# Attention inside an adaLN block: exponentials two query tiles ahead, softmax scale folded into W_Q and b_Q

## The chip, the cores and the metric

The kernel runs on one core of one Trainium2 chip. The metric is device time in microseconds of one execution. TensorE (PE) multiplies matrices into PSUM, VectorE (DVE) and ScalarE (ACT) read PSUM and SBUF, GpSimd (POOL) reads SBUF only, and SyncE (SP) issues the transfers. Each engine works through its own queue in order and waits on semaphores that the others raise.

## The reference

The input x has 2 batches of 1024 tokens with 256 channels. A small condition vector yields shifts, scales and gates. What matters here is the attention over 16 heads of width 128:

```
h = layernorm(x) * (1 + ca) + sa
q, k, v = h @ W_Q + b_Q, h @ W_K + b_K, h @ W_V + b_V      # per head
scores = q k^T / sqrt(128);  scores = where(causal, scores, -1e5)
attn = softmax(scores);      z = attn @ v
out = sum over heads z @ W_O + b_O
x = x + ga * out
```

A second layernorm and a mixture of 8 experts (top 2) with its own gate follow.

## The kernel before, in words

Three blocks follow each other: `prepare` (condition, first layernorm, weights of the first pair of heads), `attend` (attention) and `experts`. An engine enters a block only when all have left the one before.

`attend` loops over 8 pairs of heads. The first and the last pair are written out, the six between are a loop. A pair has 4 units (batch 0 head 0, batch 0 head 1, batch 1 head 0, batch 1 head 1), and a unit 8 query tiles of 128 rows, q = 0 to 7. Tile q has (q+1)*128 key columns, since the mask is causal. All four compute engines run the same list of steps (u, q), given by `schedule` (L594); what each does in a step is written out by hand, and that order is its queue.

For one query tile the work is a chain over the engines:

- TensorE, `score` (L821): three products of high and low parts into one of two score tiles, `s_tiles[q % 2]` in PSUM. It waits until the exponential of tile q-2 has read that tile.
- DVE, `maximum` (L1085): adds the mask to the diagonal 128 columns and takes their maximum in one operation (L1091), the maximum of the rest of the row (L1094), and forms minus the scaled larger one (L1098).
- ACT, `exponential` (L981): exp(SCALE * s - SCALE * max) from PSUM into `probs`, with the row sum (L987). There are four slots for probs, so it also waits for `half_lo` of tile q-4.
- DVE, `invert` (L1101): the reciprocal of the row sum.
- POOL, `half_hi` (L680): probs times the reciprocal, as fp16 high half. DVE, `half_lo` (L1132): the low half.
- SP: two transposing transfers per tile into `pT`. TensorE, `attend_values` (L874): z from pT and the values, in bank c = 0 (tiles 0 to 3) or c = 1 (tiles 4 to 7).

In step q TensorE makes the scores of tile q+2, DVE the maximum of tile q+2 and the reciprocal of q+1, ACT the exponential of q+1, POOL `half_hi` of q+1, and DVE ends its step with `half_lo` of q.

Between these lie the pieces of the lists PIECES_EVEN and PIECES_ODD (L38 to L42), at fixed steps: in odd units values at 0, 1, 6, 7, in even units the output projection (wo) at 0, 1, 6, 7; in both the projections of the next unit (proj: q and k) at 2, 3, 6, 7; z bank 1 of the unit before at 4 and z bank 0 of this one at 5. proj, values and wo alternate between two PSUM banks, `p_bank`; TensorE waits in `bank_free` (L578) until the piece before in that bank has been taken out. Taking out is ACT's first copy (hi, L996, L1012, or a plain copy, L1001, L1017), and for proj and z also DVE's lo part (L1122, L1145), which waits for ACT's. On ACT and DVE, z is taken one step later than TensorE makes it. In ACT's step the exponential stands ahead of the pieces; in DVE's, maximum and reciprocal ahead of the pieces, and `half_lo` behind them:

```
# ACT                                    # DVE
exponential(*after(i, u, q, 1))          maximum(*after(i, u, q, AHEAD))
                                         invert(*after(i, u, q, 1))
TAKE[what](bank_of(n, k), ...)           TAKE[what](bank_of(n, k), ...)
                                         half_lo(i, u, q)
```

POOL also splits the weights of the next pair into high and low parts (W_V at step 0 of unit 2, W_Q and W_K at step 0 of unit 3), and DVE bounds the size of the next pair's values at step 2 of unit 2 (`bound`, L1106, a chain of small operations, L255 to L263). In `prepare` ACT makes the high parts of the first weights (L344) as soon as they have landed, POOL the low parts (L336) after its two powers (L332).

Of the kernel before, what the change touches and what calls it, by code (L numbers as in the profile page):

```python
# [5 lines left out]
P = 128  # L6
# [4 lines left out]
QT = SEQ // P  # L11
# [254 lines left out]
def prepare(nc, sb, sem, g):  # L266
# [6 lines left out]
    with ExitStack() as scope:  # L273
# [23 lines left out]
        ones_ready, wv_squared, bound_in, norm_psum = (sem(n) for n in ("ones_ready", "wv_squared", "bound_in", "first_norm_psum"))  # L297
        chain = sem("prep_chain")
# [5 lines left out]
        with nc.Block() as block:  # L304
# [16 lines left out]
            def _(pool):  # L321
# [7 lines left out]
                for half in range(2):  # L329
                    t = slice(HT * half, HT * (half + 1))  # L330
                    pool.wait_ge(var_ready, half + 1)
                    pool.tensor_tensor(rstd[:, t], var[:, t], power[:, t], ALU.pow).then_inc(guess_ready, 1)  # L332
                for kind in range(3):
# [5 lines left out]
            def _(act):  # L339
                act.wait_ge(cond_in, 16)  # L340
                nc.scalar.activation(cexp[:, :, :], condT[:, :, :], ACT.Exp, scale=-1.0).then_inc(c_exp, 1)
                for kind in range(3):
                    act.wait_ge(w_in[kind], 16)
                    nc.scalar.activation(w_qkv[0][:, kind, :, :].rearrange("p c n -> p (c n)"), raw[:, part(kind)],  # L344
                                         ACT.Copy).then_inc(whi_ready, 1)
# [55 lines left out]
            def _(dve):  # L401
# [61 lines left out]
                dve.wait_ge(bias_in, 16)  # L463
                bound_values(nc, v, link, g, norm_bank[:, 0:2 * DH], 0)
# [6 lines left out]
def attend(nc, sb, sem, g):  # L471
# [11 lines left out]
    with ExitStack() as scope:  # L483
# [3 lines left out]
        def split(name, shape):  # L487
# [17 lines left out]
        m_diag, m_rest, neg_max, row_sum, inv_sum, inv_scaled = (  # L505
            sbl(n, [P, SLOTS]) for n in ("m_diag", "m_rest", "neg_max", "row_sum", "inv_sum", "inv_scaled"))
# [10 lines left out]
                 "raw_qkv_in", "raw_o_in", "mask_zero", "mask_ready", "w_hi", "w_split",  # L517
                 "scores", "partial_max", "max_ready", "exp_done", "inv_ready", "inv_scaled",
# [106 lines left out]
        with nc.Block() as block:  # L625
# [52 lines left out]
            def _(pool):  # L678
# [47 lines left out]
                def pair(i, first, last):  # L726
                    for u, q, _, _, more in schedule(first, last):
# [4 lines left out]
                        if (u, q) == (2, 0) and not last:  # L732

                            wait_apart(pool, pool_spare, (S["raw_qkv_in"], 16 * (i + 1)), (S["v_psum"], v_to(i, 1, 3)))
                            split_weights(raw_qkv[:, 2, :], w_of(2), wsplit_to(i, 1))
                        if (u, q) == (3, 0) and not last:
                            for kind in range(2):
# [241 lines left out]
            def _(act):  # L979
                act_spare = (S["mask_ready"], [act.alloc_register(f"act_until_{n}") for n in range(2)])  # L980
                def exponential(i, u, q):  # L981
# [6 lines left out]
                                         scale=SCALE, accum_out=row_sum[:, s:s + 1]).then_inc(S["exp_done"], 1)  # L988
# [52 lines left out]
                def pair(i, first, last):  # L1041
                    for u, q, pieces, _, more in schedule(first, last):
                        if more:
                            exponential(*after(i, u, q, 1))
# [22 lines left out]
                exponential(0, 0, 0)  # L1067
# [13 lines left out]
            def _(dve):  # L1081
                dve_spare = (S["mask_ready"], [dve.alloc_register(f"dve_until_{n}") for n in range(2)])
                v = nc.vector

                def maximum(i, u, q):  # L1085
                    s = q % SLOTS
                    t = s_tiles[q % 2]
                    n = tiles_to(i, u, q)
                    wait_apart(dve, dve_spare, (S["scores"], n))
                    diag = t[:, q * P:(q + 1) * P]  # L1090
                    v.tensor_tensor_reduce(out=diag, in0=diag, in1=mask[:, :], scale=1.0, scalar=-3e38, op0=ALU.add,  # L1091
                                           op1=ALU.max, accum_out=m_diag[:, s:s + 1]).then_inc(S["partial_max"], 1)
                    if q:
                        v.tensor_reduce(out=m_rest[:, s:s + 1], in_=t[:, 0:q * P], axis=AX.X,  # L1094
                                        op=ALU.max).then_inc(S["partial_max"], 1)
                    wait(dve, S["partial_max"], (2 * QT - 1) * UNITS * i + (2 * QT - 1) * u + 2 * q + 1)
                    other = m_rest if q else m_diag
                    v.tensor_scalar(neg_max[:, s:s + 1], m_diag[:, s:s + 1], other[:, s:s + 1], -SCALE,  # L1098
                                    ALU.max, ALU.mult).then_inc(S["max_ready"], 1)
# [628 lines left out]
```

## Time and profile before

| | us |
|---|---|
| median of 3 runs | 1035.39 (1034.97 to 1035.54) |
| the profiled execution | 1034.97 |
| its span, first to last instruction | 1033.2 |

| engine | busy us | share of the span |
|---|---|---|
| PE (matmul) | 936.6 | 91% |
| DVE | 809.6 | 78% |
| POOL | 658.8 | 64% |
| ACT | 481.6 | 47% |

The mean granted TensorE clock is 0.974 of full speed. The attention part covers some 850 us of the span (exponentials run from 35.7 to 883.0 us), the experts follow. Busy time of an engine is time in which one of its instructions ran; the name behind an arrow is what ended a wait.

### The profile page before, as it was taken

The numbers are of one execution on the slowest core, as the hardware profiler recorded it, in microseconds if no ns is written. First come the engines' busy times: TensorE is split into PE (matmuls) and PEld (weight loads), VectorE is DVE, ScalarE is ACT, GpSimd is POOL, SyncE is SP. The second block draws the span as 40 slices with busy tenths as digits, with TensorE's granted clock in tenths as the row PEclk, the third lists the DMA queues.
The fourth block names the chain that finished last, engine by engine and source line by source line (L and its number), as shares of the span: only waits on it lengthen the run. The fifth ranks groups of instructions, "written<-read, shape, count | busy, mean of one in ns | idle before, by whom it ended". The sixth has DMA issues, their size and how long they took to land. (4 is left out here: it accounts for less than half of the span.)

```text
span 1033.2 us, 20161 instructions
## 1 busy us (share of the span) xinstructions
PE 936.6 (91%) x5441; PEld 739.0 (72%) x5441; DVE 809.6 (78%) x2114; ACT 481.6 (47%) x953; POOL 658.8 (64%) x851
## 2 busy tenths in 40 slices
PE   5889898989999999999999999999999995888997
PEld 5677676767777677777777777777777674667886
DVE  7588786887788778877887788778879978677666
ACT  2465454544554455445554454445544443233432
POOL 2468675766676767676767676767676776244534
PEclk9899999999999999999999999999999997798999
DMA  5255455555544454445544554455445572420001
GB/s 174 58 89 96 89 132 89 95 91 97 127 93 90 91 129 96 89 87 128 101 84 87 128 101 85 89 128 99 87 86 102 133 134 55 77 72 1 22 21 41
DMA packets 322102, 94.80 MB, mean 92 GB/s; under 512 B 312433, under 2 KB 318705, under 8 KB 321905
## 3 DMA queue, kind: packets, MB, share of 16 engines
q1 hardware_dynamic: 322032, 94.08, 44.1%
q14 instruction: 51, 0.41, 0.1%
q8 instruction: 19, 0.31, 0.1%
HBM read 16.42 MB, written 2.10 MB: 18 GB/s over the span
## 5 line engine op out<-in xcount | busy, mean ns | idle before, releaser
L685 POOL TENSOR_SCALAR halves<-probs,inv_sum 128x128 f16<-128x128 f32 (+7 forms) x256 | 222.8, 870 | 256.2 <-issue 171.4
L1137 DVE SCALAR_TENSOR_TENSOR halves<-probs,inv_scaled,halves 128x128 f16<-128x128 f32 (+7 forms) x256 | 264.5, 1033 | 45.3 <-POOL inv_scaled L687 45.0
L987 ACT ACTIVATE probs<-s_tile,neg_max 128x128 f32<-128x128 f32 (+7 forms) x256 | 188.9, 738 | 200.1 <-DVE neg_max L1098 199.3
L1094 DVE TENSOR_REDUCE m_rest<-s_tile 128x1 f32<-128x128 f32 (+6 forms) x224 | 153.1, 684 | 0.0
L814 PE MATMUL s_tile<-k_hi,q_hi 128*128 128x512 f32 (+3 forms) x384 | 139.5, 363 | 13.7 <-ACT probs L987 13.2
L814 PE MATMUL z_bank<-pT,v_hi 128*128 128x512 f16 (+3 forms) x384 | 127.2, 331 | 23.1 <-DMA pT<-halves 22.0
L815 PE MATMUL s_tile<-k_lo,q_hi 128*128 128x512 f32 (+3 forms) x384 | 134.2, 349 | 0.0
L816 PE MATMUL s_tile<-k_hi,q_lo 128*128 128x512 f32 (+3 forms) x384 | 133.5, 348 | 0.0
L815 PE MATMUL z_bank<-pT,v_hi 128*128 128x512 f16 (+3 forms) x384 | 126.7, 330 | 0.0
L816 PE MATMUL z_bank<-pT,v_lo 128*128 128x512 f16 (+3 forms) x384 | 123.3, 330 | 0.0
L814 PE MATMUL p_bank<-h_hi,w_qkv_hi 128*128 128x512 f32 x256 | 104.2, 407 | 15.0 <-POOL w_qkv_lo L718 10.0
L1091 DVE CUSTOM_DVE_ANT_0 s_tile<-s_tile,mask 128x128 f32<-128x128 f32 x256 | 74.6, 291 | 53.9 <-PE s_tile L816 52.5
L815 PE MATMUL p_bank<-h_lo,w_qkv_hi 128*128 128x512 f32 x256 | 101.5, 397 | 0.0
L816 PE MATMUL p_bank<-h_hi,w_qkv_lo 128*128 128x512 f32 x256 | 100.9, 394 | 0.0
L814 PEld LDWEIGHTS s_tile<-k_hi,q_hi 128*128 128x128 f32 x384 | 73.6, 192 | 31.5 <-ACT probs L987 21.8
L695 POOL TENSOR_TENSOR acc<-acc,projected 128x512 f32<-128x512 f32 x60 | 92.8, 1546 | 0.0
L814 PEld LDWEIGHTS z_bank<-pT,v_hi 128*128 128x128 f16 x384 | 37.8, 98 | 67.5 <-issue 40.4
L814 PE MATMUL p_bank<-w_o_hi,z_hi 128*128 128x256 f32 x256 | 77.5, 303 | 9.1 <-DVE z_lo L1145 4.7
L687 POOL TENSOR_SCALAR inv_scaled<-inv_sum 128x1 f32<-128x1 f32 x256 | 84.9, 332 | 0.0
L703 POOL TENSOR_TENSOR v_lo<-x_first,v_hi 128x512 f16<-128x512 f32 x64 | 78.1, 1220 | 5.5
L815 PEld LDWEIGHTS s_tile<-k_lo,q_hi 128*128 128x128 f32 x384 | 73.9, 193 | 8.5
L816 PEld LDWEIGHTS s_tile<-k_hi,q_lo 128*128 128x128 f32 x384 | 73.4, 191 | 8.5
(228 smaller groups left out, 2264.2 us busy)
## 6 DMA issues: line engine op xcount, KB each, us to landing
pT<-halves SPq DMA_TRANSPOSE x512, 2.6
raw<-in_wqkv SPq DMA_DIRECT2D x7, 768.0 KB, 4.9
raw<-in_wo SPq DMA_DIRECT2D x8, 256.0 KB, 2.9
out<-acc SPq DMA_DIRECT2D x3, 512.0 KB, 3.0
acc<-in_x SPq DMA_DIRECT2D x2, 512.0 KB, 4.9
wm<-in_wmod SPq DMA_DIRECT2D x1, 1024.0 KB, 9.0
acc<-in_x SPq DMA_DIRECT2D x1, 1024.0 KB, 11.2
raw<-in_wa SPq DMA_DIRECT2D x1, 1024.0 KB, 5.3
```

What stands on the lines that cost most here:

```text
L685: pool.tensor_scalar(halves[s][:, 0, 0:q + 1, :], probs[s][:, 0:(q + 1) * P].rearrange("p (k n) -> p k n", n=P), inv_sum[:, s:s + 1], P_SC ...
L687: pool.tensor_scalar(inv_scaled[:, s:s + 1], inv_sum[:, s:s + 1], P_SCALE, None, ALU.mult).then_inc(S["inv_scaled"], 1)
L695: pool.tensor_tensor(dst, dst, projected[k % 2][:, :], ALU.add).then_inc(S["wo_added"], 1)
L703: pool.tensor_tensor(lo, v_out[k % 2], hi, ALU.subtract).then_inc(S["v_lo"], 1)
L814: mm(dst, a[0], b[0], start=start, stop=False)
L815: mm(dst, a[0], b[1], start=False, stop=False)
L816: return mm(dst, a[1], b[0], start=False, stop=stop)
L987: nc.scalar.activation(probs[s][:, 0:w], s_tiles[q % 2][:, 0:w], ACT.Exp, bias=neg_max[:, s:s + 1], scale=SCALE, accum_out=row_sum[:, s:s ...
L1091: v.tensor_tensor_reduce(out=diag, in0=diag, in1=mask[:, :], scale=1.0, scalar=-3e38, op0=ALU.add, op1=ALU.max, accum_out=m_diag[:, s:s + ...
L1094: v.tensor_reduce(out=m_rest[:, s:s + 1], in_=t[:, 0:q * P], axis=AX.X, op=ALU.max).then_inc(S["partial_max"], 1)
L1137: v.scalar_tensor_tensor(out=halves[s][:, 1, 0:q + 1, :], in0=probs[s][:, 0:(q + 1) * P].rearrange("p (k n) -> p k n", n=P), scalar=inv_sc ...
```

## The change

The exponential moves one step earlier on ACT: in step q it is now that of tile q+2, still ahead of the pieces. The scale 1/sqrt(128) leaves the exponential and the maximum: POOL multiplies W_Q of each pair by it in place (in `prepare` for the first pair, and at step 0 of unit 2 for the next one), and DVE multiplies b_Q once. The mask is added by an operation of its own (`mask_diagonal`), and one reduce over the whole row gives the negated maximum. On DVE the reciprocal of tile q+1 moves between the two.

```diff
@@ prepare, POOL
+                pool.wait_ge(w_in[0], 16)
+                pool.tensor_scalar(raw[:, part(0)], raw[:, part(0)], SCALE, 1.0, ALU.mult, ALU.mult).then_inc(wq_scaled, 1)
                 for kind in range(3):
@@ prepare, ACT
                 for kind in range(3):
                     act.wait_ge(w_in[kind], 16)
+                    if kind == 0:
+                        act.wait_ge(wq_scaled, 1)
@@ prepare, DVE
                 dve.wait_ge(bias_in, 16)
+                v.tensor_scalar(biases[:, 0, :], biases[:, 0, :], SCALE, None, ALU.mult)
@@ attend, POOL, step 0 of unit 2
                             split_weights(raw_qkv[:, 2, :], w_of(2), wsplit_to(i, 1))
+                            pool.tensor_scalar(raw_qkv[:, 0, :], raw_qkv[:, 0, :], SCALE, 1.0, ALU.mult, ALU.mult).then_inc(S["wq_scaled_in"], 1)
                         if (u, q) == (3, 0) and not last:
+                            wait(pool, S["wq_scaled_in"], i + 1)
@@ attend, ACT
                     nc.scalar.activation(probs[s][:, 0:w], s_tiles[q % 2][:, 0:w], ACT.Exp, bias=neg_max[:, s:s + 1],
-                                         scale=SCALE, accum_out=row_sum[:, s:s + 1]).then_inc(S["exp_done"], 1)
+                                         accum_out=row_sum[:, s:s + 1]).then_inc(S["exp_done"], 1)
@@ attend, ACT, pair
-                    for u, q, pieces, _, more in schedule(first, last):
-                        if more:
-                            exponential(*after(i, u, q, 1))
+                    for u, q, pieces, ahead, _ in schedule(first, last):
+                        if ahead:
+                            exponential(*after(i, u, q, AHEAD))
@@ attend, ACT, ahead of the first pair
-                exponential(0, 0, 0)
+                for q in range(AHEAD):
+                    exponential(0, 0, q)
@@ attend, DVE
+                def mask_diagonal(i, u, q):
+                    wait_apart(dve, dve_spare, (S["scores"], tiles_to(i, u, q)))
+                    diag = s_tiles[q % 2][:, q * P:(q + 1) * P]
+                    v.tensor_tensor(diag, diag, mask[:, :], ALU.add).then_inc(S["masked"], 1)
+
                 def maximum(i, u, q):
                     s = q % SLOTS
-                    t = s_tiles[q % 2]
-                    n = tiles_to(i, u, q)
-                    wait_apart(dve, dve_spare, (S["scores"], n))
-                    diag = t[:, q * P:(q + 1) * P]
-                    v.tensor_tensor_reduce(out=diag, in0=diag, in1=mask[:, :], scale=1.0, scalar=-3e38, op0=ALU.add,
-                                           op1=ALU.max, accum_out=m_diag[:, s:s + 1]).then_inc(S["partial_max"], 1)
-                    if q:
-                        v.tensor_reduce(out=m_rest[:, s:s + 1], in_=t[:, 0:q * P], axis=AX.X,
-                                        op=ALU.max).then_inc(S["partial_max"], 1)
-                    wait(dve, S["partial_max"], (2 * QT - 1) * UNITS * i + (2 * QT - 1) * u + 2 * q + 1)
-                    other = m_rest if q else m_diag
-                    v.tensor_scalar(neg_max[:, s:s + 1], m_diag[:, s:s + 1], other[:, s:s + 1], -SCALE,
-                                    ALU.max, ALU.mult).then_inc(S["max_ready"], 1)
+                    wait(dve, S["masked"], tiles_to(i, u, q))
+                    v.tensor_reduce(out=neg_max[:, s:s + 1], in_=s_tiles[q % 2][:, 0:(q + 1) * P], axis=AX.X,
+                                    op=ALU.max, negate=True).then_inc(S["max_ready"], 1)
@@ attend, DVE, pair
                         if ahead:
-                            maximum(*after(i, u, q, AHEAD))
+                            mask_diagonal(*after(i, u, q, AHEAD))
                         if more:
                             invert(*after(i, u, q, 1))
+                        if ahead:
+                            maximum(*after(i, u, q, AHEAD))
```

## Rows read from the trace of the kernel before

**Rows 1.** Busy time by stretch: window, its length, busy us (instructions), PEclk, DMA share, GB/s.
```profile
353.00:458.00 105.00, 99.38 (x584) 76.87 (x583) 84.08 (x219) 52.36 (x106) 73.29 (x97) 1.00 0.50 101
```
**Rows 2.** Timeline, SP: start, duration, engine, line, operation, tiles, count.
```profile
360.76 0.34 SPq L636 DMA_DIRECT2D raw<-in_wo  x1
...
465.14 0.34 SPq L636 DMA_DIRECT2D raw<-in_wo  x1
```
**Rows 3.** Waits: engine, line, releaser, total us, times, longest.
```profile
ACT probs L987 <- DVE neg_max L1098: 199.3, 129, 4.7
...
PE z_bank L814 <- DMA pT<-halves: 22.0, 14, 3.2
...
PE s_tile L814 <- ACT probs L987: 13.2, 12, 3.0
```
**Rows 4.** Timeline, PE, end of unit 1 and beginning of unit 2.
```profile
399.44 0.39 PE L814 MATMUL z_bank<-pT,v_hi 128*128 128x512 f16 x1
...
404.65 0.40 PE L814 MATMUL p_bank<-h_hi,w_qkv_hi 128*128 128x512 f32 x1
...
408.60 0.38 PE L814 MATMUL p_bank<-w_o_hi,z_hi 128*128 128x256 f32 x1 [0.30 <-DVE q_lo L1122]
...
413.24 0.44 PE L814 MATMUL p_bank<-h_hi,w_qkv_hi 128*128 128x512 f32 x1
...
422.90 0.50 PE L814 MATMUL s_tile<-k_hi,q_hi 128*128 128x512 f32 x1
```
**Rows 5.** Timeline, ACT, the same stretch.
```profile
398.68 0.68 ACT L1012 ACTIVATE z_hi<-z_bank,biases 128x512 fp32r<-128x512 f32 x1
401.33 1.12 ACT L987 ACTIVATE probs<-s_tile,neg_max 128x1024 f32<-128x1024 f32 x1 [1.98 <-DVE neg_max L1098]
...
404.56 0.69 ACT L996 ACTIVATE k_hi<-p_bank,biases 128x512 fp32r<-128x512 f32 x1 [0.70 <-PE p_bank L816]
405.14 0.36 ACT L987 ACTIVATE probs<-s_tile,neg_max 128x128 f32<-128x128 f32 x1
```
**Rows 6.** Timeline, DVE, the same stretch.
```profile
399.75 0.30 DVE L1091 CUSTOM_DVE_ANT_0 s_tile<-s_tile,mask 128x128 f32<-128x128 f32 x1 [1.25 <-PE s_tile L816]
...
405.28 0.75 DVE L1122 SCALAR_TENSOR_TENSOR k_lo<-p_bank,biases,k_hi 128x512 fp32r<-128x512 f32 x1 [0.66 <-ACT k_hi L996]
```
**Rows 7.** Groups by form, DVE, 353 to 458: count, busy us, mean ns, idle before.
```profile
L1137 DVE SCALAR_TENSOR_TENSOR halves<-probs,inv_scaled,halves 128x896 f16<-128x896 f32 x4 | 4.6, 1142 | 0.0
...
L1094 DVE TENSOR_REDUCE m_rest<-s_tile 128x1 f32<-128x896 f32 x4 | 4.3, 1086 | 0.0
```
**Rows 8.** Timeline, DVE, step 2 of unit 2.
```profile
416.54 0.42 DVE L255 TENSOR_REDUCE size_of<-z_bank 128x1 f32<-128x256 f32 x1
...
420.00 0.62 DVE L1137 SCALAR_TENSOR_TENSOR halves<-probs,inv_scaled,halves 128x384 f16<-128x384 f32 x1
```
**Rows 9.** DMA issues: count, median us from issue to landing.
```profile
pT<-halves SPq DMA_TRANSPOSE x512, 2.6
```
**Rows 10.** The page's costliest groups, POOL: busy us, mean ns, idle before.
```profile
L685 POOL TENSOR_SCALAR halves<-probs,inv_sum 128x128 f16<-128x128 f32 (+7 forms) x256 | 222.8, 870 | 256.2 <-issue 171.4
```
**Rows 11.** Timeline, POOL, beginning of unit 2.
```profile
408.47 1.66 POOL L701 CAST v_hi<-x_first 128x512 f16<-128x512 f32 x1
```
**Rows 12.** Timeline of the prologue.
```profile
9.33 1.88 ACT L344 ACTIVATE w_qkv_hi<-raw 128x512 fp32r<-128x512 f32 x3 [6.71 <-DMA raw<-in_wqkv]
...
13.29 1.02 POOL L332 TENSOR_TENSOR rstd<-var,power 128x4 f32<-128x4 f32 x1 [5.42 <-DVE var L433]
...
22.09 0.60 ACT L358 ACTIVATE gates<-z_bank 128x512 f32<-128x512 f32 x1 [1.13 <-PE z_bank L396]
...
25.80 0.15 DVE L414 COPY mod<-p_bank 128x4 f32<-128x4 f32 x1
```
**Rows 13.** Timeline, PE, unit 0 of pair 1.
```profile
164.02 0.58 PE L814 MATMUL z_bank<-pT,v_hi 128*128 128x512 f16 x1 [3.24 <-DMA pT<-halves]
```
**Rows 14.** Busy time by stretch, behind that wait.
```profile
164.80:168.00 3.20, 3.20 (x19) 2.18 (x18) 0.33 (x2) 0.61 (x1) 0.00 (x0) 0.68 0.57 113
```

More of the change, by code:

```diff
@@ L297, in prepare @@
         ones_ready, wv_squared, bound_in, norm_psum = (sem(n) for n in ("ones_ready", "wv_squared", "bound_in", "first_norm_psum"))
+        wq_scaled = sem("wq_scaled")
         chain = sem("prep_chain")
@@ L504, in attend @@
         mask = sbl("mask", [P, P])
-        m_diag, m_rest, neg_max, row_sum, inv_sum, inv_scaled = (
-            sbl(n, [P, SLOTS]) for n in ("m_diag", "m_rest", "neg_max", "row_sum", "inv_sum", "inv_scaled"))
+        neg_max, row_sum, inv_sum, inv_scaled = (
+            sbl(n, [P, SLOTS]) for n in ("neg_max", "row_sum", "inv_sum", "inv_scaled"))
         x_first, xn_first = g["x_first"], g["xn_first"]
@@ L516, in attend @@
                  "gates_ready", "weighed", "res_ready", "var2_ready", "guess2", "xn2_ready", "h2_T", "h2_full", "h2_lo", "squared",
-                 "raw_qkv_in", "raw_o_in", "mask_zero", "mask_ready", "w_hi", "w_split",
-                 "scores", "partial_max", "max_ready", "exp_done", "inv_ready", "inv_scaled",
+                 "raw_qkv_in", "raw_o_in", "mask_zero", "mask_ready", "w_hi", "w_split", "wq_scaled_in",
+                 "scores", "masked", "max_ready", "exp_done", "inv_ready", "inv_scaled",
                  "half_hi", "half_lo", "wv_squares", "norm_psum", "v_bound", "bound_chain", "z_psum", "z_hi", "z_lo",
@@ L1254, in _ @@
                 for q in range(AHEAD):
+                    mask_diagonal(0, 0, q)
                     maximum(0, 0, q)
```

## The prediction, made before the changed kernel was run

> **What bounds the kernel now.** I read the busy time by stretches first. In a middle pair of heads TensorE is busy 99.4 of 105 us at full clock; DVE 84, POOL 73, ACT 52 [rows 1]. So TensorE sets the pace, and a pair can win 5.6 us at most. A pair lasts 104.4 us (the load of W_O is issued at 360.76 and for the next pair at 465.14 [rows 2]; four units of 26.1), and there are eight.
>
> Second, the waits. TensorE waited 13.2 us in all for an exponential to free a score tile and 22.0 for transposed halves. ACT waited 199.3 us for a row maximum, the largest wait of the profile, and it cost little: ACT has time, and in the order of before nothing urgent stands behind the waiting exponential [rows 3].
>
> Third, the timeline around the end of a unit (unit 1 of pair 3), engine by engine, because the change swaps orders there. Call "step q" what each engine issues for query tile q; 0', 1' are tiles of the next unit. TensorE in steps 5, 6, 7: score 7, z bank 0 (399.44), score 0', values 2, projection 2, score 1', projection 3 (404.65), values 3, score 2', and the next unit's first piece at 408.60. The p banks alternate, and each piece from 404.65 on needs the bank emptied one to two pieces earlier [rows 4]. ACT at the same time: z_hi at 398.68, exponential 7 at 401.33 (after 1.98 us of waiting), then z_hi and values, k_hi 404.56, exponential 0' at 405.14 [rows 5]. DVE: mask and maximum of tile 7 from 399.75, k_lo at 405.28 after waiting 0.66 for k_hi [rows 6]. DVE serves in each step: maximum of q+2, inverse, the lo parts of the step's banks (each behind ACT's hi part), half_lo(q). ACT does exponential q+1 first, whose maximum DVE made a step earlier. So ACT's hi parts hang on nothing DVE does in the same step.
>
> **The change part by part.**
>
> 1. *Exponential two tiles ahead.* ACT's step q now begins with exponential q+2, whose maximum DVE makes in its own step q. Behind it in ACT's queue are the step's hi parts, behind those, on DVE, the lo parts, behind them half_lo(q), and behind that the next step's mask. So each step with a lo part (2, 3, 5, 6, 7) becomes one serial chain DVE, ACT, ACT, DVE, DVE. I price it from the rows, with t=0 at the mask of tile 7, which waits for TensorE's score as before:
> - Durations: a DVE operation grows 133 ns per 128 columns (reduce of 256 columns 0.42, of 896 1.086), so the reduce over 1024 is 1.22 [rows 7, 8]; half_lo of 896 is 1.14, of 768 1.01 by the same slope, and its successor starts about 0.08 before its end [rows 7]. The exponential is 1.12 for 1024 and 0.36 for 128, thus 0.47 for 256; hi parts 0.68, lo parts 0.65 until the next starts, done after 0.75 [rows 5, 6]. Handing over costs 0.03 (k_hi ends 405.25, k_lo starts 405.28), to TensorE about 0.13.
> - Step 5: mask 0.32, reduce 1.22, exponential at 1.57, z_hi at 2.69, z_lo at 3.40, half_lo(5) at 4.05. Step 6: mask of 0' at 4.98, exponential 5.62, z_hi 5.98, values 6.63, done 7.32, k_hi 7.25, k_lo 7.97, half_lo(6) 8.62. Step 7: mask of 1' at 9.68, exponential 10.45, q_hi 10.92, q_lo 11.64, done 12.38.
> - TensorE: projection 3 can start when values 2 has left its bank, 7.32+0.13 = 7.45; before it was 404.65-399.75 = 4.90. The next unit's first piece starts at 12.5; before 408.60-399.75 = 8.85. That is 3.65 us more per unit, as idle TensorE (2.6, then about 1).
> - From the first piece to the next score 7: TensorE 408.60 to 422.90 and 1.48 for the score itself, 15.8, and 0.3 until the mask, 16.1 [rows 4]. DVE's chain beside it: step 2 starts 4.95 in (413.24-408.60+0.3); steps 2, 3, 4 by the same prices are 3.9, 4.3 and 2.2, end 15.3. TensorE still sets this stretch, barely.
> - A unit is then 12.5+16.1 = 28.6, four are 114.4 against 104.4.
> - Unit 2 also holds the bound of the values on DVE, from 416.54 to the next half_lo at 420.00: 3.45 us [rows 8]. Before it lay beside TensorE's work; now it is in the chain: 15.3+3.45, with 0.6 for POOL (part 3), is 19.4 against 16.1, +3.3. half_lo(3) comes as much later and its transposes land 2.6 after that [rows 9], which z bank 0 of unit 2 waits for, beside DVE's delay.
> - A pair: 117.7, +13.3. Eight pairs: +106.
> - What goes: TensorE's wait for exponentials (13.2 in all). It lies inside the 104.4, so it is counted already: I compare whole pairs.
>
> 2. *Mask and maximum.* Gone: the masked reduce (0.30) and the small operation that forms the negated maximum, with its wait. New: a plain addition of 128 columns on PSUM, which no row shows. Below it stands nothing (0); above, the lo part of 512 columns with two inputs, 0.75 [rows 6]. I take 0.29, like the masked reduce of 0.30 of the same tile, which it is nearest to. The reduce runs over 128 columns more (+0.13). On DVE this about cancels, and it is in the chain above. The inverse moves ahead of the maximum, so POOL can start half_hi 0.4 to 1.2 earlier. That wins nothing while the end of the unit is late. If the mask cost 0.75, three of them in 12.5 give +1.4 a unit, +43; if nothing, -27.
>
> 3. *Scaling W_Q on POOL.* 512 columns once per pair in step 0 of unit 2; POOL's scaled copy of halves takes 0.87 in the mean (576 columns) [rows 10]. Upper bound: the cast of 512 columns at 408.47 took 1.66 [rows 11]. POOL is busy from there until half_hi of tile 1, for which DVE waits, so it counts; less the 0.4 of the earlier inverse, it is 0.5 to 1.3; I used 0.6. By the Trainium skill (SBUF — State Buffer, "Who interferes with whom"), a DVE instruction with two SBUF inputs and a GpSimd instruction that reads SBUF exclude each other for a whole instruction. The 1.66 lies beside a half_lo, which has two such inputs, so the trace agrees; by that rule the scaling would be at its upper bound whenever it starts behind a half_lo, +0.7 a pair, 1149 in all.
>
> 4. *Prologue.* POOL scales W_Q only after both of its powers, the second at 13.29 for 1.02; ACT's weight copies, now at 9.33, wait for that: 14.3+0.87, about 15.2. Everything behind them on ACT moves 5.9, the last gate copy from 22.7 to 28.6. DVE ended at 25.95 anyway [rows 12], so +2.6. Bounds: 0 (TensorE's and ACT's later work shrinks into idle time) and 5.9.
>
> 5. The scaling of b_Q (one small DVE operation in the prologue) is hidden by ACT's later end. The exponential without a scale costs the same.
>
> Sum: 106+2.6 = +109 on the profiled execution's 1034.97 (span 1033.2 and 1.8 around it; the median of runs is 0.4 above): **1143 us**.
>
> **The rivals.**
> - *Faster, 1020.* The serial chain doesn't form because ACT's hi parts would wait for TensorE anyway; then the exponential's wait goes (13.2), the weights come 0.4 a pair earlier (3), and the prologue takes 2.6: 1035-13-3+2.6 = 1021. It decides if hi parts start later than maximum and exponential in each step. For it: in steps 2 and 3 TensorE's piece takes 1.4 and the new chain only 0.6 more. Against it: at 398.68 z_hi ran 2.65 us before the maximum of tile 7 was done [rows 5, 6], so in step 5 it must move.
> - *No change, about 1035.* Steps 5 to 7 lose less than 1 us a unit and the removed waits pay for it. It needs k_lo's path to have 3 us of slack; DVE waited 0.66 for k_hi and TensorE 0.3 for q_lo, so there is hardly any.
> - *Half of it, 1045 to 1095.* The chain forms in step 5 only (z_hi, z_lo: +1.6 a unit, 32 units, 51: 1089), and DVE recovers in step 6 because its waits for ACT fall together.
> - *The clock falls too, 1195.* TensorE was idle for 3.24 us until 164.02, and from 164.8 to 168.0 the granted clock averaged 0.68, so part of that stretch ran at 1.2 GHz, the lower of the two levels [rows 13, 14]. The new idle time is 2.6 and 1 us per unit. One fall a unit in the stretch that TensorE bounds costs 1.7 us: 31 times, +53. The Trainium skill (TensorE: Matmul & The Clock Gate, "What's actually happening") says that the throttled clock is the default and that how busy TensorE has been of late releases it; by that, a TensorE that works most of each unit would keep its clock, and the sum would stay at 1143.
>
> **How the numbers follow.** Forecast 0.74; clock 0.05; half 0.09; no change 0.04; faster 0.08. The range takes the mask at 0.75 above (1186), and below the forecast with POOL contention, bound and mask all at their low ends and a part of the half case: 1095. Slower by over 0.2% 0.88, within 0.2% 0.04, faster 0.08; 0.2% is about what a measurement tells from no change.
>
> **What would show it.** Right: middle pairs of 115 to 119 us; TensorE waiting for ACT's values copy and DVE's k_lo or q_lo for 2 to 3 us at the end of each unit; z_hi directly behind the 1024-wide exponential; no wait for exponentials on TensorE; prologue's first matmul of the pairs near 28.8. Wrong: a pair under 106 us, or TensorE's new idle time before z banks alone.

## The result and the profile after

The changed kernel takes 1152.7 us in the median of four runs (1149.4 to 1156.34), beside 1035.18 us for the kernel before in the same session (1034.32 to 1035.54). The ratio is 1.1137 [1.1098, 1.1177] (in brackets its 95% interval, here and below): 11.4% slower. The forecast was 1143 us, so direction and size held; several of its parts did not.

The page of the kernel after, its span, busy times and the granted clock by slices:

```profile
span 1153.9 us, 19500 instructions
...
PE 961.1 (83%) x5441; PEld 758.2 (66%) x5441; DVE 776.4 (67%) x1635; ACT 469.6 (41%) x953; POOL 605.5 (52%) x859
...
PEclk9989999999999999999989999999999998687999
```

Every engine but TensorE is busy for less time than before (DVE 776 against 810 us, ACT 470 against 482, POOL 606 against 659), and TensorE's share fell from 91% to 83%. Less busy time in a longer span points to the order of the work and not to its cost; the experiments test that. The profiled execution took 1156.34 us.

A pair of heads first, by SP's timeline (start, duration, engine, line) and by the busy time of that stretch (window, its length, then PE, PEld, DVE, ACT, POOL, clock, DMA share, GB/s):

```profile
406.14 0.34 SPq L642 DMA_DIRECT2D raw<-in_wo  x1
...
524.54 0.34 SPq L642 DMA_DIRECT2D raw<-in_wo  x1
...
406.10:524.50 118.40, 100.36 (x580) 77.24 (x579) 80.06 (x160) 50.65 (x105) 66.42 (x97) 0.99 0.44 89
```

The pair lasts 118.4 us where it lasted 104.4 [rows 2]. TensorE works as long as it did (100.4, before 99.4 in the 105 us of [rows 1]), so it now idles 18 us in a pair instead of some 5.6, and the clock stood at 0.99: at the higher of its levels, 2.4 GHz, nearly throughout.

What it idles for stands in the waits (engine, line, releaser, total us, times, longest):

```profile
ACT probs L995 <- DVE neg_max L1102: 549.2, 256, 6.1
...
DVE z_lo L1149 <- ACT z_hi L1020: 97.4, 63, 2.6
DVE q_lo L1126 <- ACT q_hi L1004: 92.3, 64, 3.8
...
DVE k_lo L1126 <- ACT k_hi L1004: 72.0, 62, 2.5
...
PE z_bank L822 <- DMA pT<-halves: 56.2, 32, 3.4
PE p_bank L822 <- DVE q_lo L1126: 45.1, 30, 3.0
...
PE p_bank L822 <- ACT x_first L1009: 17.1, 10, 3.4
PE p_bank L822 <- DVE z_lo L1149: 16.3, 12, 1.7
...
PE s_tile L822 <- ACT probs L995: 13.5, 10, 5.1
```

All 256 exponentials now wait for their maximum, 549.2 us against 199.3 in 129 cases [rows 3]. Behind them in ACT's queue stand the hi parts, so DVE waits for those: 97, 92 and 72 us for z, q and k. On TensorE that shows as 78.5 us of waits for banks (45.1+17.1+16.3) and 56.2 for transposed halves, where it was 22.0 [rows 3]. The wait for exponentials, which should have gone, is 13.5 (13.2 before).

The end of unit 1 of pair 3, the stretch of [rows 4 to 6]. ACT:

```profile
450.47 1.11 ACT L995 ACTIVATE probs<-s_tile,neg_max 128x1024 f32<-128x1024 f32 x1 [1.38 <-DVE neg_max L1102]
...
451.57 0.68 ACT L1020 ACTIVATE z_hi<-z_bank,biases 128x512 fp32r<-128x512 f32 x1
...
459.74 0.68 ACT L1004 ACTIVATE q_hi<-p_bank,biases 128x512 fp32r<-128x512 f32 x1
```

DVE in the same steps:

```profile
448.88 0.30 DVE L1097 TENSOR_TENSOR s_tile<-s_tile,mask 128x128 f32<-128x128 f32 x1
...
449.21 1.22 DVE L1102 TENSOR_REDUCE neg_max<-s_tile 128x1 f32<-128x1024 f32 x1
452.29 0.75 DVE L1149 SCALAR_TENSOR_TENSOR z_lo<-z_bank,biases,z_hi 128x512 fp32r<-128x512 f32 x1 [1.85 <-ACT z_hi L1020]
452.95 1.01 DVE L1141 SCALAR_TENSOR_TENSOR halves<-probs,inv_scaled,halves 128x768 f16<-128x768 f32 x1
453.88 0.29 DVE L1097 TENSOR_TENSOR s_tile<-s_tile,mask 128x128 f32<-128x128 f32 x1
...
460.45 0.75 DVE L1126 SCALAR_TENSOR_TENSOR q_lo<-p_bank,biases,q_hi 128x512 fp32r<-128x512 f32 x1 [1.21 <-ACT q_hi L1004]
```

And TensorE:

```profile
449.37 0.39 PE L822 MATMUL z_bank<-pT,v_hi 128*128 128x512 f16 x1 [0.61 <-DMA pT<-halves]
...
456.20 0.50 PE L822 MATMUL p_bank<-h_hi,w_qkv_hi 128*128 128x512 f32 x1 [1.46 <-ACT x_first L1009]
...
461.33 0.38 PE L822 MATMUL p_bank<-w_o_hi,z_hi 128*128 128x256 f32 x1 [1.52 <-DVE q_lo L1126]
...
479.53 0.38 PE L822 MATMUL z_bank<-pT,v_hi 128*128 128x512 f16 x1 [2.41 <-DMA pT<-halves]
```

Read them side by side: maximum until 450.43, exponential at 450.47, z_hi at 451.57, z_lo at 452.29, half_lo at 452.95, the next mask at 453.88. In this stretch neither engine works while the other does. Before, z_hi had run at 398.68, ahead of the mask of tile 7 [rows 5, 6]. In the last row TensorE meets z bank 0 of the following unit, unit 2, and waits 2.41 us for transposes. Such a wait stands in every unit of this pair (1.34, 0.61, 2.41 and 2.16 us); the forecast named unit 2 alone. How much of it is loss is read below.

### The profile page after: what moved, and what is told of

Read it like the earlier page. It is cut to its first block and busy times, and to the rows that moved or that the text cites. A ratio compares the mean times of both kernels' runs of the same rounds, so it can differ in the third digit from the quotient of the medians.

```text
span 1153.9 us, 19500 instructions
## 1 busy us (share of the span) xinstructions
PE 961.1 (83%) x5441; PEld 758.2 (66%) x5441; DVE 776.4 (67%) x1635; ACT 469.6 (41%) x953; POOL 605.5 (52%) x859
## 5 line engine op out<-in xcount | busy, mean ns | idle before, releaser
L691 POOL TENSOR_SCALAR halves<-probs,inv_sum 128x128 f16<-128x128 f32 (+7 forms) x256 | 195.3, 763 | 430.1 <-issue 272.8
L995 ACT ACTIVATE probs<-s_tile,neg_max 128x128 f32<-128x128 f32 (+7 forms) x256 | 189.9, 742 | 549.2 <-DVE neg_max L1102 549.2
L1141 DVE SCALAR_TENSOR_TENSOR halves<-probs,inv_scaled,halves 128x128 f16<-128x128 f32 (+7 forms) x256 | 238.3, 931 | 14.4 <-POOL inv_scaled L693 14.1
L1102 DVE TENSOR_REDUCE neg_max<-s_tile 128x1 f32<-128x128 f32 (+7 forms) x256 | 193.4, 755 | 0.1
L822 PE MATMUL z_bank<-pT,v_hi 128*128 128x512 f16 (+3 forms) x384 | 130.9, 341 | 56.2 <-DMA pT<-halves 56.2
L822 PE MATMUL s_tile<-k_hi,q_hi 128*128 128x512 f32 (+3 forms) x384 | 140.0, 365 | 13.6 <-ACT probs L995 13.5
L823 PE MATMUL z_bank<-pT,v_hi 128*128 128x512 f16 (+3 forms) x384 | 131.6, 343 | 0.0
L822 PE MATMUL p_bank<-h_hi,w_qkv_hi 128*128 128x512 f32 x256 | 106.3, 415 | 26.8 <-ACT x_first L1009 17.1
L1149 DVE SCALAR_TENSOR_TENSOR z_lo<-z_bank,biases,z_hi 128x512 fp32r<-128x512 f32 x64 | 48.0, 751 | 97.4 <-ACT z_hi L1020 97.4
L1126 DVE SCALAR_TENSOR_TENSOR q_lo<-p_bank,biases,q_hi 128x512 fp32r<-128x512 f32 x64 | 48.1, 751 | 92.3 <-ACT q_hi L1004 92.3
L1126 DVE SCALAR_TENSOR_TENSOR k_lo<-p_bank,biases,k_hi 128x512 fp32r<-128x512 f32 x64 | 48.0, 750 | 72.0 <-ACT k_hi L1004 72.0
L822 PE MATMUL p_bank<-w_qkv_hi,h_hi 128*128 128x256 f32 x256 | 76.4, 298 | 21.2 <-DVE q_lo L1126 20.9
L1097 DVE TENSOR_TENSOR s_tile<-s_tile,mask 128x128 f32<-128x128 f32 x256 | 74.7, 292 | 21.6 <-PE s_tile L824 19.4
L822 PEld LDWEIGHTS p_bank<-w_o_hi,z_hi 128*128 128x128 f32 x256 | 50.0, 195 | 49.4 <-issue 30.4
```

What stands on the lines that cost most here:

```text
L691: pool.tensor_scalar(halves[s][:, 0, 0:q + 1, :], probs[s][:, 0:(q + 1) * P].rearrange("p (k n) -> p k n", n=P), inv_sum[:, s:s + 1], P_SC ...
L822: mm(dst, a[0], b[0], start=start, stop=False)
L823: mm(dst, a[0], b[1], start=False, stop=False)
L995: nc.scalar.activation(probs[s][:, 0:w], s_tiles[q % 2][:, 0:w], ACT.Exp, bias=neg_max[:, s:s + 1], accum_out=row_sum[:, s:s + 1]).then_in ...
L1097: v.tensor_tensor(diag, diag, mask[:, :], ALU.add).then_inc(S["masked"], 1)
L1102: v.tensor_reduce(out=neg_max[:, s:s + 1], in_=s_tiles[q % 2][:, 0:(q + 1) * P], axis=AX.X, op=ALU.max, negate=True).then_inc(S["max_ready ...
```

## The experiments

Theory A is the forecast's: the exponential's place in ACT's queue makes the chain, and the chain is the loss. Theory B: the other edits (mask, maximum over the row, scaling on POOL) carry a good part. Theory C: the clock does.

**The order taken back, all else as changed.** `EARLY_AT` is an empty tuple, so that ACT issues exponential q+2 behind the pieces of step q instead of ahead of them:

```diff
-                        if ahead:
+                        if ahead and q in EARLY_AT:
                             exponential(*after(i, u, q, AHEAD))
...
+                        if ahead and q not in EARLY_AT:
+                            exponential(*after(i, u, q, AHEAD))
```

> The changed kernel with ACT's order of before: the exponential of tile q+2 stands behind the pieces of step q, which is the same queue as one tile ahead at the head of step q+1. Mask, maximum, scaling of W_Q and b_Q stay as changed. Theory 'serial chain': the whole loss was in the order on ACT, so 1030 to 1038 us (1.7 for the later end of the prologue, less what POOL and DVE win). Rival 'DVE and POOL edits': the loss comes from the plain mask with its extra wait, the wider reduce or the scaling on POOL; then it stays over 1100.

Measured: 1030.88 us beside 1034.88, ratio 0.9963 [0.9941, 0.9986]. TensorE's waits in this kernel:

```profile
PE z_bank L823 <- DMA pT<-halves: 27.5, 20, 2.2
PE s_tile L823 <- ACT probs L996: 11.1, 17, 3.7
...
PE p_bank L823 <- POOL w_qkv_lo L725: 6.9, 7, 1.0
PE p_bank L823 <- DVE q_lo L1129: 5.9, 29, 0.3
```

The 45.1 us for q_lo in the kernel after are 5.9 (7.5 before the change), and the pair from the load of W_O at 358.87 to the one at 462.96 lasts 104.1. As expected: all of the loss hangs on this one line of order.

**The order alone, in the kernel before.** The lines that move ACT's exponential and nothing else.

> The kernel before with nothing but the exponential moved two tiles ahead on ACT. Serial chain: 1148 to 1165 us (as changed, with 0.1 us more of DVE work in each step's chain and without the 1.7 of the prologue). Rival 'DVE and POOL edits': 1035 or, by the removed waits for exponentials (13 us), 1022.

Measured: 1162.83 us, ratio 1.1260 [1.1208, 1.1312], 1% more than the whole change costs; a pair lasts 119.8 (409.07 to 528.89). It came as expected, and theory B falls: the other edits give back about 1% on top of this order. It also bears on theory C: the mean granted clock in this profile is 0.967, higher than the 0.955 of the change as a whole, and yet it is the slowest kernel of all.

**Which steps carry it.** With the order taken back everywhere else, the exponential stands ahead of the pieces only in steps 5, 6, 7 (first run) or, with `(2, 3)` in this line, only in steps 2 and 3 (second):

```diff
-    EARLY_AT = ()
+    EARLY_AT = (5, 6, 7)
```

> The changed kernel with the exponential ahead of the pieces only in steps 5, 6 and 7, behind them in steps 0 to 4. Serial chain: the end of the unit still takes 12.4 us from the mask of tile 7 to the next unit's first piece (8.9 before), the other stretch goes back to what it was: 3.5 times 31 is 109 less the waits of before that it absorbs (about 1.4 a unit), 1095 to 1145 us, middle 1120. If the loss sat in steps 2 and 3: 1040.

> The changed kernel with the exponential ahead of the pieces only in steps 2 and 3. Serial chain: mask, reduce, exponential, hi, lo and half_lo of steps 2 and 3 come to 10.4 us with step 4, beside 11.3 of TensorE, so it adds 0 to 1 us a unit: 1035 to 1065, middle 1045. If the loss sat in these steps: over 1100.

Measured: 1118.44 us, 1.0791 [1.0741, 1.0841], for steps 5 to 7; 1099.72 us, 1.0639 [1.0594, 1.0684], for steps 2 and 3. The first came as expected. The second is a miss: 35 us above the upper end of its range. The forecast had said that in these steps the chain still ends ahead of TensorE (15.3 against 16.1) and costs nothing but in unit 2.

To see where the time goes, cut each unit of pair 3 in two: from the mask of tile 7 to the next unit's first piece on TensorE (the end of the unit), and from there to the next mask of tile 7 (the beginning of the next one). In us, from the starts in the timelines:

| | end of unit 0, 1, 2, 3 | beginning of unit 1, 2, 3, 0 of the next pair |
|---|---|---|
| before | 9.57, 8.85, 9.79, 8.87 | 15.84, 16.88, 17.69, 16.87 |
| forecast | 12.5 each | 16.1, 19.4, 16.1, 16.1 |
| after | 12.93, 12.45, 12.81, 12.73 | 15.64, 17.40, 17.21, 16.94 |
| order taken back | 10.08, 9.13, 10.01, 8.86 | 15.63, 16.86, 17.23, 16.30 |
| ahead in 5 to 7 | 14.28, 12.46, 12.68, 12.48 | 15.63, 15.87, 15.80, 16.53 |
| ahead in 2 and 3 | 9.79, 9.79, 12.56, 9.85 | 16.66, 18.58, 18.59, 16.73 |

Against the order taken back, the exponential ahead in steps 2 and 3 costs 8.5 us in this pair, 4.5 of them in the beginnings: DVE comes to the mask of tile 7 late. The other 3.9 lie in the ends, where TensorE waits for transposes:

```profile
PE z_bank L823 <- DMA pT<-halves: 70.8, 33, 3.2
```

one long wait a unit, and the DVE timeline that leads to one of them:

```profile
387.99 0.75 DVE L1129 SCALAR_TENSOR_TENSOR q_lo<-p_bank,biases,q_hi 128x512 fp32r<-128x512 f32 x1 [1.76 <-ACT q_hi L1005]
...
392.38 0.75 DVE L1129 SCALAR_TENSOR_TENSOR k_lo<-p_bank,biases,k_hi 128x512 fp32r<-128x512 f32 x1 [1.84 <-ACT k_hi L1005]
393.04 0.74 DVE L1144 SCALAR_TENSOR_TENSOR halves<-probs,inv_scaled,halves 128x512 f16<-128x512 f32 x1
```

DVE loses 1.76 and 1.84 us to the hi parts; half_lo of tile 3 ends at 393.78; with 2.6 us for the transposes [rows 9] that is 396.4, and in the same trace z bank 0 starts at 396.66 after 1.33 us of waiting. So the chain of steps 2 and 3 has two dates, the mask of tile 7 and this transfer, and it misses both.

Part of this loss is the clock's. In unit 2 the wait is 3.17 us, and the matmuls behind it ran at the lower level, 1.2 GHz (window, its length, busy times, the clock third from the end):

```profile
451.00:454.50 3.50, 3.04 (x11) 1.52 (x12) 2.87 (x4) 1.86 (x4) 1.19 (x2) 0.50 0.58 115
```

That end of a unit is 12.56 us long. The same one in pair 1 has the same wait, a clock of 1.00 (225 to 236) and 9.78 us, so the fall costs 2.8 of the 3.9. In the same way the 14.28 us in the run with steps 5 to 7 hold a stretch, 410.0 to 414.5, with a clock of 0.62.

The two losses (+84 and +65 us) do not add up to that of both (+117.5). The table shows one reason: the late transposes cost little where TensorE has to wait at the end of the unit anyway. With steps 2 and 3 in addition to 5 to 7, the ends of units 1 to 3 are 12.45, 12.81 and 12.73 beside 12.46, 12.68 and 12.48, while the beginnings grow by 1.5, 1.4 and 0.4.

**The first repair: half_lo ahead of the lo parts on DVE**, in the changed kernel:

```diff
@@ attend, DVE, pair: ahead of the lo parts and the bound
+                        half_lo(i, u, q)
...
-                        half_lo(i, u, q)
```

> The changed kernel with half_lo(q) on DVE ahead of the step's lo parts (and of the bound in unit 2). It then runs while ACT does the exponential and the hi part, 1.8 us into which it fits. Serial chain: the end of the unit shrinks from 12.4 to 10.5 us (0.93 and 1.06 taken out), half_lo(3) and so the transposes that z bank 0 waits for come 1 to 3 us earlier, a unit is 26.6 to 27.5: 1055 to 1085 us. Rival 'the wait for ACT alone costs it': half_lo's place is no matter, 1150.

Measured: 1094.69 us beside 1032.41, ratio 1.0595 [1.0577, 1.0612], above the range that was expected. Its waits on TensorE:

```profile
PE p_bank L822 <- DVE z_lo L1149: 43.7, 16, 3.3
...
PE z_bank L822 <- DMA pT<-halves: 6.6, 9, 0.8
```

The transposes are in time (6.6 us, was 56.2). The ends of units 1 and 3 of pair 3 last 10.46 and 10.56 us, which is the 10.5 that was expected; those of units 0 and 2 last 13.10 and 13.30, no less than as changed. There the W_O piece of step 6 waits for z_lo, which DVE starts only when ACT's z_hi is there, and z_hi still stands behind the 1024-wide exponential:

```profile
403.04 0.58 PE L822 MATMUL p_bank<-w_o_hi,z_hi 128*128 128x256 f32 x1 [2.48 <-DVE z_lo L1149]
...
403.00:405.80 2.80, 2.76 (x13) 2.76 (x14) 2.33 (x5) 1.05 (x3) 2.24 (x2) 0.50 0.65 125
```

In the kernel after, the same piece (at 424.84) waits 1.57 us for z_lo, behind 1.34 us for transposes: the wait has moved. And behind it the clock stood at 0.50, so this matmul of 256 columns took 0.58 us, where one behind a wait took 0.38 in the kernel after (461.33).

**The second repair: ACT's copies of the z banks ahead of the exponential**, the other hi parts behind it, in the changed kernel:

```diff
+                        for n, what, k in pieces:
+                            if what == "z":
+                                TAKE[what](bank_of(n, k), *target(i, u, what, k), k)
                         if ahead:
                             exponential(*after(i, u, q, AHEAD))
...
-                            if what in TAKE and not (what == "wo" and last and u == UNITS - 1):
+                            if what in TAKE and what != "z" and not (what == "wo" and last and u == UNITS - 1):
```

> The changed kernel with ACT's z copies ahead of the exponential of the same step, all other pieces behind it as changed. Serial chain: in step 5 z_lo no longer waits for the exponential of tile 7 (1024 columns), the mask of 0' comes at 3.1 us after that of tile 7 instead of 5.0, values leave their bank in time (4.9 as before the change), only step 7 still hangs on its exponential, first piece of the next unit at 10.1 instead of 12.4: 2.4 us a unit less, 1075 to 1095 us. If the chain did not start in step 5: 1150.

Measured: 1110.82 us, ratio 1.0755 [1.0726, 1.0784], slower than expected: steps 6 and 7 and steps 2 and 3 keep their chains, with 56.0 us for transposes and 46.6 for q_lo on TensorE. Step 5 is one link of the loss, not the bulk of it. Here too the clock had a part, 0.61 from 462.0 to 466.0, behind a wait of 2.37 us for transposes.

**Both repairs, the exponentials still ahead.**

> The changed kernel with both repairs: ACT's z copies ahead of the exponential, and half_lo ahead of the lo parts on DVE. The exponentials of all steps with projections are still ahead of their hi parts. Serial chain: mask of 0' at 3.1 us after that of tile 7, values leave their bank at 4.8, k_lo done 6.3, mask of 1' 6.2, q_lo done 8.9, next unit's first piece at 9.0 to 9.3 (8.9 before the change, 12.4 as changed); half_lo(3) early, so little waiting for transposes. A unit of 25.5 to 26.8: 1030 to 1055 us. If the two repairs act on the same 2 us (not additive): 1085 to 1095.

Measured: 1048.26 us beside 1033.91, ratio 1.0169 [1.0114, 1.0224]. This is in the expected range and still 1.7% slower than before. The single repairs took off 58 and 42 us, both together 104 of the 117.5. What is left on TensorE:

```profile
PE p_bank L822 <- DVE z_lo L1152: 29.3, 17, 2.3
PE p_bank L822 <- DVE q_lo L1129: 15.0, 30, 2.4
PE s_tile L822 <- ACT probs L995: 10.7, 11, 3.0
...
PE z_bank L822 <- DMA pT<-halves: 6.9, 9, 1.0
```

**What the clock adds in these runs.** The mean granted clock, taken from 1 and times the span, is the time that the clock withheld in a profiled execution; 26.9 us before ((1-0.974) x 1033.2). Above that stand 25 us in the kernel after (clock 0.955), 11 with the order alone (0.967), 14 and 19 with steps 5 to 7 and steps 2 and 3 (0.963, 0.958), 22 and 20 with the first and the second repair (0.955, 0.958), and none with both (0.974). These are estimates of the most that it can have added. Less 22 and 20 us, the two single repairs would have come out at 1072 and 1091, inside their ranges: what they missed is about what the clock withheld. No run holds the clock fixed, so this share is worked out and not shown.

**Whether the early exponential can win anything.** It stands ahead only in steps 0 and 1, where no lo part follows.

> The changed kernel with the exponential ahead of the pieces only in steps 0 and 1, where ACT's copies have no lo part behind them on DVE. Serial chain: no chain through DVE, so no loss: within 0.5% of the kernel with the order back (ratio 0.996 to 0.998), 1026 to 1036. Rival 'any wait ahead of a copy costs': the copies of wo and values leave their banks 1 to 1.5 us later, twice a unit, 1060 to 1100.

Measured: 1030.99 us, ratio 0.9989 [0.9956, 1.0022], as expected; TensorE waits 11.0 us for exponentials, as with the order taken back (11.1). An exponential two tiles ahead is worth nothing measurable even where it harms nobody.

**Is there more in the other edits?** The kernel with the order taken back, and POOL's scaling of the first W_Q moved between its two powers in the prologue:

```diff
                 for half in range(2):
+                    if half == 0:
+                        pool.wait_ge(w_in[0], 16)
+                        pool.tensor_scalar(raw[:, part(0)], raw[:, part(0)], SCALE, 1.0, ALU.mult, ALU.mult).then_inc(wq_scaled, 1)
...
-                pool.wait_ge(w_in[0], 16)
-                pool.tensor_scalar(raw[:, part(0)], raw[:, part(0)], SCALE, 1.0, ALU.mult, ALU.mult).then_inc(wq_scaled, 1)
```

> The changed kernel with ACT's order of before, and in the prologue the scaling of W_Q between POOL's two powers instead of behind them. The prologue ends 1.5 to 1.7 us earlier than with the order back alone (ratio 0.9963): ratio 0.994 to 0.996, 1029 us. If the later end of the prologue is hidden: unchanged, 0.996.

And this with half_lo ahead of the lo parts in steps 2 and 3:

> As the last, and half_lo ahead of the lo parts in steps 2 and 3 on DVE, so that the transposes z bank 0 waits for are issued 1 to 3 us earlier (TensorE waited 27.5 us in all for them with the order back). The lo parts come 0.6 to 0.7 later, for which there are 2 us of slack until steps 6. Expected: 15 to 25 us less waiting, 1005 to 1018 us, ratio 0.972 to 0.985. Rival: the transposes are bound by the DMA queue, no gain.

Measured: 1030.42 us, ratio 0.9981 [0.9962, 1.0], and 1030.7 us, 0.9993 [0.9974, 1.0011]. The first moved the first load of W_O from 29.27 to 26.38, and the next one only from 148.26 to 146.66; of that nothing can be told in the whole. The second, which was to gain where waits went, missed its 1005 to 1018 by far. Its TensorE waits:

```profile
PE z_bank L824 <- DMA pT<-halves: 18.9, 18, 2.5
PE s_tile L824 <- ACT probs L997: 18.0, 18, 3.7
```

The wait for transposes fell from 27.5 to 18.9 us, and the one for exponentials rose from 11.1 to 18.0. A pair stays at 104.2 (356.53 to 460.74), with TensorE busy for 98.8 of it. From the mask of tile 7 of unit 2 to that of unit 3 it has 26.80 us (27.24 with the order taken back), but from that of unit 1 to that of unit 2 it has 26.96 (25.99): what one wait gave, another nearby took. So the one version below the kernel before by more than its interval is the changed kernel with ACT's order taken back, by 0.4%; its three near relatives, measured at other times, have 0.998 to 0.999, so this gain is small and not confirmed.

## Why the prediction was right, and where its steps were off

**The chain at the end of a unit: right.** From the mask of tile 7 (448.88) TensorE starts projection 3 after 7.32 us (forecast 7.45) and the next unit's first piece after 12.45 (forecast 12.5). This is unit 1, from which it was priced; the other three have 12.73 to 12.93. The new mask operation, which no row had shown, takes 0.30 (assumed 0.29), the reduce over 1024 columns 1.22 (1.22), half_lo of 768 1.01 (1.01). Of the signs that were named, z_hi directly behind the 1024-wide exponential came, and TensorE waiting for ACT's values copy and for q_lo. Those waits are 1.46 and 1.52 us, shorter singly than the 2 to 3 that were named; together they are 3.0 of the 3.6 by which the stretch grew (12.45 less 8.85). The middle pairs last 117.5 to 119.8, where 115 to 119 was named. "No wait for exponentials on TensorE" did not come.

**The pair: right as a sum, wrong in its parts.** Forecast 117.7, measured 118.4 from load to load. In pair 3 the stretches from one mask of tile 7 to the next, beginning with that of unit 0, are 28.6, 29.9, 30.0 and 29.7 us, where 28.6, 31.9, 28.6 and 28.6 had been forecast. Two errors cancel, which is luck.

*The bound of the values on DVE was priced too high.* The beginning of unit 2 took 17.40 us, not 19.4. The bound's 3.45 us in [rows 8] are 1.93 in the kernel after (469.85 to 471.78). Why shows the timeline of DVE and POOL together, in the kernel before:

```profile
416.59 1.28 POOL L695 TENSOR_TENSOR acc<-acc,projected 128x512 f32<-128x512 f32 x1
417.00 0.90 DVE L256 SCALAR_TENSOR_TENSOR size_of<-size_of,h_bound 128x1 f32<-128x1 f32 x1
...
418.68 1.29 DVE L263 TENSOR_SCALAR biases<-biases,v_scale  x1 [0.18 <-DVE v_scale L261]
418.69 1.25 POOL L695 TENSOR_TENSOR acc<-acc,projected 128x512 f32<-128x512 f32 x1
```

and in the kernel after:

```profile
469.60 0.69 POOL L691 TENSOR_SCALAR halves<-probs,inv_sum 128x512 f16<-128x512 f32 x1
...
470.30 0.22 DVE L256 SCALAR_TENSOR_TENSOR size_of<-size_of,h_bound 128x1 f32<-128x1 f32 x1
470.43 1.29 POOL L701 TENSOR_TENSOR acc<-acc,projected 128x512 f32<-128x512 f32 x1
...
471.30 0.44 DVE L263 TENSOR_SCALAR biases<-biases,v_scale  x1 [0.18 <-DVE v_scale L261]
```

Operations on one or two columns last until POOL's addition ends: 417.90 beside 417.87, 419.97 beside 419.94, and after 471.74 beside 471.72. L256 at 470.30 had only an operation of POOL on one column beside it (470.26, 0.21 us) and took 0.22; in the prologue of the kernel before, where POOL was idle, the two took 0.22 and 0.23 (21.40 and 22.09). So the 3.45 held some 1.7 us of waiting for POOL, and the 1.93 some 0.2; how much depends on what POOL does at the moment. The Trainium skill (SBUF — State Buffer, "Who interferes with whom") says that a DVE instruction with two SBUF inputs, or in a mode that takes both of its ports, and a GpSimd instruction that reads SBUF exclude each other for a whole instruction. The rows of L256, which has two SBUF inputs, agree; L263 has one, and they do not show in which mode it ran. The forecast used that rule for POOL's scaling and did not turn it on its own term.

*The beginnings of unit 3 and of the next unit 0 were priced too low,* at 16.1 where they took 17.21 and 16.94. The forecast let the chain of steps 2, 3 and 4 end at 15.3, ahead of TensorE's 16.1. This is the step that was off. In the beginning of unit 1 TensorE did come last (15.64 us), but in the other three the mask of tile 7 follows right behind half_lo, without a wait for its score: DVE's chain came last. The price of the three steps was nearly right: from the mask of step 2 to that of tile 7 they took 10.79 and 10.75 us (priced 10.4). But that mask stood 6.42 and 6.19 us behind the unit's first piece, priced at 4.95. In unit 3 DVE waits for POOL just ahead of it, which splits the weights there, and half_lo of 256 columns takes 1.44 us beside POOL's addition (496.45 to 497.75):

```profile
496.59 1.44 DVE L1141 SCALAR_TENSOR_TENSOR halves<-probs,inv_scaled,halves 128x256 f16<-128x256 f32 x1 [1.52 <-POOL inv_scaled L693]
```

At the border of the pairs DVE's first mask (524.20) comes after 1.65 us of waiting. The view names a score for it that had been done at 519.90; it was 1.97 us before the change too (464.85), and its cause is open. That these two waits are what is missing in the two units was not tested.

*The forecast spread the pair evenly, and it is not even.* Before the change the four stretches are 25.4, 25.7, 27.5 and 25.7 us; the forecast took 26.1 for each and priced its parts from the rows of one. Its 16.1 is TensorE's work alone. In that very unit the mask stood 16.88 us behind the first piece, since DVE was not free earlier:

```profile
425.48 0.29 DVE L1091 CUSTOM_DVE_ANT_0 s_tile<-s_tile,mask 128x128 f32<-128x128 f32 x1
```

*The late transposes were priced in unit 2 alone.* They come in every unit, but by the table above they cost 0.3 us at most at the end of units 1 to 3 in the changed kernel. With the exponential ahead in steps 2 and 3 only they cost about 1 us in pair 3, and 2.8 more by the clock that fell behind them.

**Part 2, mask and maximum.** On DVE they were to cancel. They win a little: with the order in place the change as a whole is 1% faster than the order alone. With the order alone the ends of the units in pair 3 are as long as in the changed kernel (12.42 to 12.74), and the beginnings are longer, 15.92, 18.11, 17.88 and 17.53 us, so the gain lies where DVE sets the pace. Which of the edits brings it was not separated.

**Part 3, POOL's scaling of W_Q.** It takes 0.62 us (464.37), not 0.87, and DVE waited 0.48 for POOL behind it, where 0.6 was used. The sum with the scaling at its upper bound, 1149, is nearer to the measured 1152.7 than the forecast is, but the scaling is short, so the nearness is an accident.

**Part 4, prologue.** ACT's weight copies start at 15.47 (forecast 15.2); the first matmul of the pairs is at 27.98, before 26.27: +1.7 instead of +2.6. This scatters from one execution to the next: in the eight profiles with this prologue the first load of W_O stands between 27.9 and 29.4, in the mean 2.4 us behind the 26.2 of before, so the forecast may well have been right.

**The sum.** Between the profiled spans lie 120.7 us: 1.7 of prologue, 100.4 for the seven pairs from the first load of W_O to the eighth (27.94 to 879.98, before 26.22 to 777.83), and 18.5 from there to the end. The five middle pairs grew by 14.1 each (forecast 13.3), the first by 18.3, the second by 11.7, the last with the rest by 18.5. Of the 12 us that the forecast lacks against this, 4 are in the middle pairs and 9 in the first two and the last; the prologue gives 1 back. In the first two pairs and the last stretch the granted clock had been below 1.00 before as well, and was lower after (0.94, 0.96 and 0.90; 0.96, 0.98 and 0.92 before), which may be a cause; no run isolated it.

**The rivals.** *Faster* needed the exponential's wait to go; it is 13.5 us. The early exponential takes over waiting for its maximum, and with DVE late the maximum is late as well, so TensorE meets the same wait; the run with steps 0 and 1 shows that it doesn't go even without harm. *No change* needed slack at the end of the unit, and there was none: 12.45 us for 8.85. *Half of it* said that only step 5 forms the chain; the run that moves the z copies alone has 1110.82, so the other steps carry most. *The clock falls too* came in part. The profiled span holds 51.9 us that the clock withheld ((1-0.955) x 1153.9), before it was 26.9 ((1-0.974) x 1033.2). These 25 us are the most that the clock can have added, about a fifth of the loss. In the pair shown it stood at 0.99 and the pair is 14 us longer all the same. One pair later it fell in unit 2, behind a wait of 2.43 us for transposes:

```profile
597.66 0.38 PE L822 MATMUL z_bank<-pT,v_hi 128*128 128x512 f16 x1 [2.43 <-DMA pT<-halves]
...
600.00:604.00 4.00, 3.74 (x20) 3.58 (x19) 2.50 (x6) 1.40 (x4) 1.29 (x2) 0.50 0.42 83
```

The stretch from the mask of tile 7 there to the next lasts 31.8 us, where it is 30.0 in pair 3: a fall costs 1.8, about the 1.7 that this rival gave it, but among the middle pairs of this profile only one stretch is lengthened in this way. The Trainium skill (TensorE: Matmul & The Clock Gate, "What's actually happening") says that recent activity releases the higher clock; by that an engine busy 83% of the span was expected to keep it. In pair 3 the trace agrees; over the whole span the mean fell from 0.974 to 0.955, so the busy share of the span was no sufficient guide.

## What to carry to other kernels

Issuing an operation earlier on a strictly ordered queue is only free if all of its inputs are ready when it gets there: everything behind it inherits its wait. Before a producer and its consumer are put into the same step of two engines, write down what stands behind each of them, and follow the ring (here maximum, exponential, hi part, lo part, half_lo, next mask) to where it closes. Follow it to every consumer with a date of its own, here the mask and the transposes, and ask whether the consumer stands still right behind anyway: then its wait costs little, until the other one is repaired. Price each of the units that repeat, and not one for all. When a duration from the profile is carried into a new schedule, look at what the other engines did beside it; a tiny operation of about 1 us is a wait, not a price. And where a repair misses, look at the clock behind the waits that are left before the chain is blamed.

## What the runs showed of the hardware

A DVE operation on one column took 0.22 us in the kernel after and 0.90 in the one before, where its end fell on that of POOL's addition (within 0.03 us). TensorE's clock fell more often than I had expected of an engine this busy. It was at 0.50 behind single waits of 2.43 us (kernel after, pair 4), 2.48 us (first repair) and 3.17 us (steps 2 and 3 ahead), and stayed at 1.00 behind one of 2.41 us (kernel after, pair 3, 479.5 to 487.0) and one of 3.17 us (steps 2 and 3 ahead, pair 1): the waits alone do not tell when it falls. The mean did not simply follow the loss: it was lowest, 0.955, in the kernel after and with the first repair, 57 us apart, and 0.967 in the slowest kernel. With both repairs, and with the order taken back, it was 0.974, as before.
